# Where the step lies in one-hot products: in the operand read or in the PSUM write

**Profiler page.** How to read it: one execution, slowest core, us unless ns; L and a number is a source line. 1 busy time by engine, 2 the same in 40 slices (tenths; PEclk the granted TensorE clock), 3 DMA queues, 4 the chain that set the end, 5 groups by cost and what they waited for, 6 DMA issues and landing times. The chain is left out here.

```text
span 4126.8 us, 65783 instructions
## 1 busy us (share of the span) xinstructions
PE 3283.7 (80%) x12821; PEld 1931.4 (47%) x12821; DVE 2509.2 (61%) x7790; ACT 1120.9 (27%) x4133; POOL 2118.2 (51%) x2226
## 2 busy tenths in 40 slices
PE   8777777777777776788887888888778788887698
PEld 2233333434333333355555555555555555554376
DVE  6566666666666664566666666666666666665211
ACT  1121111111111110034333333434343433333200
POOL 4013223232232323677777777777777777775022
PEclk9888888888888886699999999999999999998799
DMA  1011011111001101344444444444444444448154
GB/s 41 29 31 31 29 29 29 31 31 29 29 29 31 31 29 34 96 127 127 128 128 126 126 128 129 126 127 128 128 128 126 127 128 128 127 127 92 54 185 159
DMA packets 204229, 360.87 MB, mean 87 GB/s; under 512 B 47737, under 2 KB 120746, under 8 KB 204198
## 3 DMA queue, kind: packets, MB, share of 16 engines
q0 software_dynamic: 97216, 234.52, 21.1%
q1 hardware_dynamic: 103764, 123.07, 9.4%
q10 hardware_dynamic: 3218, 2.92, 0.2%
HBM read 291.07 MB, written 69.26 MB: 87 GB/s over the span
## 5 line engine op out<-in xcount | busy, mean ns | idle before, releaser
L1301 POOL DMA_INDIRECT X<-xn_table,idxs x1666 | 1609.2, 966 | 523.2 <-issue 513.0
L1395 PE MATMUL pacc<-X,ohw 128*128 128x256 f32 x3332 | 1092.0, 427 | 328.9 <-DVE big L1499 157.2
L1499 DVE TENSOR_TENSOR big<-pacc,big 128x256 f32 x1666 | 701.4, 421 | 757.4 <-PE pacc L1395 513.6
L639 POOL DMA_INDIRECT sorted_edges<-recs,pos x392 | 391.0, 998 | 1176.1 <-DVE recs L896 1065.0
L1395 PEld LDWEIGHTS pacc<-X,ohw 128*128 128x128 f32 x3332 | 596.7, 203 | 744.9 <-issue 509.3
L1479 DVE TENSOR_SCALAR ohw<-ion,place_c,weight_c 128x128 f32<-128x128 f32 x1683 | 615.6, 367 | 0.8 <-PEq L1052 0.8
L762 PE MATMUL pkv<-wkv,xnt 128*128 128x512 f32 x784 | 474.7, 737 | 1.8 <-DVE vsb L966 1.4
L735 PE MATMUL pperm<-val,place 128*128 128x96 bf16 x1568 | 174.7, 269 | 219.0 <-DVE val L874 218.9
L831 DVE TENSOR_TENSOR ohb<-blk,iob 128x784 f16<-128x784 f16 x196 | 111.0, 566 | 337.4 <-PE pr L719 337.3
L735 PEld LDWEIGHTS pperm<-val,place 128*128 128x128 bf16 x1568 | 134.4, 120 | 348.3 <-DVE val L874 336.1
L839 DVE TENSOR_REDUCE raw<-pr 128x4 int32<-128x392 f32 x392 | 219.2, 559 | 113.8 <-PE pr L711 113.1
(11 more groups left out here) (287 smaller groups left out, 4391.3 us busy)
## 6 DMA issues: line engine op xcount, KB each, us to landing
X<-xn_table,idxs POOLq DMA_INDIRECT x1666, 2.9
slice_weights_t<-swt SPq DMA_DIRECT2D x98, 256.0 KB, 2.9
st<-slice_weights_t SPq DMA_DIRECT2D x98, 256.0 KB, 2.6
xn_table<-xnb SPq DMA_DIRECT2D x98, 128.0 KB, 1.7
xn_transposed<-xnt SPq DMA_DIRECT2D x98, 128.0 KB, 1.7
xt<-xn_transposed SPq DMA_DIRECT2D x98, 128.0 KB
xs<-in_x SPq DMA_DIRECT2D x97, 128.0 KB
xr<-in_x SPq DMA_DIRECT2D x97, 128.0 KB
```

What stands on the lines that cost most here:

```text
L639: pool.indirect_dma_start(out=rec_d, out_offset=bass.IndirectOffsetOnAxis(ap=pos[:, par, 2 * s + h:2 * s + h + 1], axis=0), in_=recs[:, pa ...
L1301: pool.indirect_dma_start(out=X[:, u, :], out_offset=None, in_=xn_d, in_offset=bass.IndirectOffsetOnAxis(ap=idxs[:, u:u + 1], axis=0)).the ...
L1395: nc.tensor.matmul(pacc[:, BANK[u], 0:D], ohw[:, u, :], X[:, u, :], start=True, stop=True).then_inc(c_xfree[u], 1)
L1499: nc.vector.tensor_tensor(to, pacc[:, BANK[u], 0:D], to, ALU.add).then_inc(c_acc, 1)
```

**Timings so far.**

| what | value |
|---|---|
| median of 3 runs | 4129.01 us |
| the profiled execution: its own time, its span | 4128.4 us, 4126.8 us |
| busy over the span: TensorE, VectorE, ScalarE, GpSimd | 80%, 61%, 27%, 51% |
| stretch 60 to 200 us (mostly count stage): TensorE busy, VectorE busy, granted clock | 119.98 us, 77.24 us, 0.91 |
| stretch 800 to 1000 us (rank stage): TensorE busy, VectorE busy, granted clock | 154.77 us, 134.18 us, 0.85 |
| period of a quad in the count stage | 3.14 us |

**Task.**

```python
xn = _layernorm(x, axis=-1)
gathered = edge_val[:, None] * xn[edge_col]          # 200000 edges
e1 = jax.ops.segment_sum(gathered, edge_row, num_segments=12500)
out = (xn - e1 * (learnable_diag + 1.0)) @ weight + bias
x = x + out + mix(xn)                                # then x + ffn(layernorm(x))
```

**Patch.** The one-hots keep their layout. The row products now read them in memory order, so a row of counts lies with the streams innermost, and the turn into columns reads its weights with a step of 4 elements. The rank products also read in memory order, and their output is a PSUM view that puts block b of stream s at word 98 s + b: successive columns are written 98 words apart. `starts8` changes its layout to match; what VectorE reads from PSUM stays as it was.

```diff
-        starts8 = esb("starts8", [NBLK, NS, NS, NBLK], BF16)
+        starts8 = esb("starts8", [NBLK, NS, NBLK, NS], BF16)
...
-        def by_stream(one):
-            return one.rearrange("p b s -> p s b")
...
-                select(starts8[:, :, :, :], ALU.not_equal, float(GS), 0, [[1000, NS], [-1000, NS], [-1, NBLK]], 1, a_pool)
+                select(starts8[:, :, :, :], ALU.not_equal, float(GS), 0, [[1000, NS], [-1, NBLK], [-1000, NS]], 1, a_pool)
...
-                        last = nc.tensor.matmul(pcr[:, par, 0:NBLK * NS], one16[:, :], by_stream(oha[par][:, j, :, :]),
+                        last = nc.tensor.matmul(pcr[:, par, 0:NBLK * NS], one16[:, :], oha[par][:, j, :, :],
                                                 start=(j == 0), stop=(j == NJ - 1))
...
-                        last = nc.tensor.matmul(pct[:, par, s:s + 1], crow[:, par, s * NBLK:(s + 1) * NBLK],
+                        last = nc.tensor.matmul(pct[:, par, s:s + 1], crow[:, par, s:NBLK * NS:NS],
                                                 one16[0:1, :], start=True, stop=True)
...
+        def of_streams(par):
+
+            return pr[:, par, 0:RW].rearrange("p (s b) -> p b s", s=NS)
...
-                        nc.tensor.matmul(pr[:, par, 0:RW], gsb[:, bass.ds(column(q, s), 1)].to_broadcast([NBLK, P]),
-                                         starts8[:, s, :, :].rearrange("b s m -> b (s m)"), start=(s == 0), stop=False,
+                        nc.tensor.matmul(of_streams(par), gsb[:, bass.ds(column(q, s), 1)].to_broadcast([NBLK, P]),
+                                         starts8[:, s, :, :], start=(s == 0), stop=False,
                                          skip_group_check=True)
...
-                        nc.tensor.matmul(pr[:, par, 0:RW], own[:, :], by_stream(ohb[:, j, :, :]), start=False,
+                        nc.tensor.matmul(of_streams(par), own[:, :], ohb[:, j, :, :], start=False,
                                          stop=False, skip_group_check=True).then_inc(b_r, 1)
...
-                        last = nc.tensor.matmul(pr[:, par, 0:RW], after[:, :], by_stream(ohb[:, j, :, :]), start=False,
+                        last = nc.tensor.matmul(of_streams(par), after[:, :], ohb[:, j, :, :], start=False,
                                                 stop=False, skip_group_check=True)
```

**After the run.** The edit cost 0.8% of the run time.

The changed kernel takes 4163.33 us, the median of 4 runs (4158.32 to 4163.51), against 4130.58 us before (4 runs); the ratio is 1.008, with a 95% interval from 1.0062 to 1.0097.

The account below looks back on a forecast made before the run. The prediction took TensorE to set the count stage's pace, and some six rank products per tile to lie on the path between TensorE and VectorE. It summed 4129 - 46 - 45 = 4038 us, range 3980 to 4120 us.

Parts of the forecast that it names:

- The count stage: Count stage: row products reading in order take about 1.4 us per eight, VectorE becomes the limit, about 46 us less.
- the rank stage's term: Rank stage: products reading in order gain about half of the possible saving, taken as 45 us.
- a free stepped write: Rank stage: if the read is the limit, each product gains up to 0.16 us at full clock, 63 to 94 us.
- one that costs what the stepped read had cost: Rank stage: the stepped PSUM write holds a column to 0.83 ns, so the stage gains nothing.
- The way to the other side: Rank stage: stepped PSUM write doubles a product to 0.66 us, costs 194 us, ends near 4275 us; one chance in five.
- The worth of reading in order: Rank stage: four to six products per tile, 98 tiles, each gaining 0.16 us: 63 to 94 us with a free write.

**Why the prediction was wrong.**

The main cause of the slowdown is the PSUM write with a step of 98 words in the rank stage, and mostly in the four products that open each quad (`gsb` with `starts8`). The rank stage grew from 1432.9 to 1513.3 us, and VectorE's waits for the products that write these sums grew with it, from 450.4 to 533.1 us. With the stepped write replaced by one in order, the products' reads left as the change made them, and VectorE's maximum reading with the step instead, the stage took 1383.0 us and the kernel 4033.85 us; with only the four opening products writing in order the kernel took 4098.5 us instead of 4163.3 us.

- **The count stage was right, in mechanism and size.** The prediction said that TensorE set the pace there, that reading in order would halve the row products, and that VectorE would become the limit, with about 46 us of its waits gone. The stage ended 45.5 us earlier, eight products took 1.49 instead of 2.95 us, and VectorE became the limit at 1.87 us a quad. With this part alone the kernel took 4086.3 us, 44 us under its before.
- **The step that failed is the rank stage's term**: a gain of "about half, 45 us", where the stage lost 80 us. It stood between two cases, a free stepped write and one that costs what the stepped read had cost, 0.83 ns a column. Neither held. The stepped write takes about 1.75 to 2 cycles a column (392 columns to a product): 0.29 to 0.33 us a product at 2.4 GHz, hardly less than the 0.33 to 0.35 us of the stepped read, but 0.57 to 0.65 us at 1.2 GHz, where the stepped read had still taken 0.35 us. So the gain from the read was swallowed at the full clock, and at the half clock the product cost nearly twice what it had.
- **The four opening products were left out of the sum.** They already read and wrote in order, so the change gave them nothing to gain, only the stepped write, and the prediction used them merely to read a rate. They follow closely on an idle stretch of TensorE (2.07 us before one set of four) and stand mostly at the half clock: by the granted clock while each ran, 179 of the 196 were wholly at it before the change, and 112 after. Their median duration rose from 534 to 928 ns, and VectorE's maximum waited longer for the `own` behind them. Writing these four alone in order gave back 65 of the 77 us that the rank products' part of the change had cost. The other 12 us stay with `own` and `after`, the products behind them, of which 590 of 735 ran wholly at the full clock in the changed kernel.
- **The way to the other side had the right mechanism and a wrong size.** The prediction gave one chance in five to a stepped write that doubles a product to 0.66 us, for six products in each of 98 tiles: 194 us lost and 4275 us in all. At the half clock `own` did take 0.65 us, but most of the `own` and `after` products ran at the full clock and took about 0.3 us, so the stage lost 80 us.
- **The worth of reading in order was real but sized too high, and was not to be had with this write.** The prediction gave 63 to 94 us if the write were free. With the write in order as well, the rank stage was 49.9 us shorter than before the change, though a product at the full clock fell from 0.33 to 0.16 us, as forecast. Why the stage gained less than 63 us stays open.
- The Trainium skill's page "PSUM — Partial Sum Buffer" (Specifications) says that a non-contiguous access pattern slows matmuls significantly. The runs agree for TensorE's writes with the one step tried, 98 words: 0.57 to 0.65 us against 0.33 us at the half clock, 0.29 to 0.33 us against 0.16 us at the full one.

**What to carry to other kernels.**

Moving a step from a matmul's operand to its PSUM output moved the cost here, and the new cost followed TensorE's clock while the old one did not. When you make such a move, price the product at both clock levels and note which of them its place in the program gets. Then ask what the other engine waits for: the time lost here, 80 us, matches the growth of VectorE's waits, 82.7 us, better than that of TensorE's busy time, 61.6 us. List every instruction that the new layout touches, those that merely have to agree with it too: here the products with nothing to gain carried the loss. If an order has to be changed somewhere, look for the engine on which the step is free; here that was VectorE's maximum, and with the step there the kernel took 4033.85 us against 4130.69 us.

**What the runs showed of the hardware that was not expected.**

- A two-byte operand read with a step of 4 elements and written to PSUM in order kept TensorE for 0.33 to 0.35 us per 392 columns at a granted clock of 0.50 and of 1.00 alike. With the read in order as well, the same product took 0.33 us at 0.50 and 0.16 us at 1.00.
- With a PSUM write of step 98 words and the read in order, the figures were 0.57 to 0.65 us at 0.50 and 0.29 to 0.33 us at 1.00: this cost scales with the clock. At 0.50 the lower figure belongs to a product behind one that writes in order (0.57 us for `after`, 0.58 us for `own` behind opening products put back in order), the upper to one behind another stepped write (0.65 us).
- VectorE's maximum over 392 PSUM words per partition took 558 ns in the median whether a stream's words lay together or 4 words apart, both with the products reading in order.
